# Residues of q and k formed in PSUM by TensorE with a minus-identity instead of by VectorE

**Profiler page.** The page is one execution under the profiler, slowest core; times in us unless marked ns, Lnnn a source line. Parts: engine busy times, 40 slices in busy tenths (PEclk is TensorE's granted clock), DMA queues, the critical chain, the costliest instruction groups (busy, mean ns, idle before and its releaser), DMA issues.

```text
span 605.6 us, 9810 instructions
## 1 busy us (share of the span) xinstructions
PE 499.8 (83%) x3574; PEld 379.8 (63%) x3589; DVE 383.4 (63%) x1021; ACT 222.8 (37%) x342; POOL 93.2 (15%) x257
## 2 busy tenths in 40 slices
PE   3006949889999898899998988999979869999783
PEld 1006713578888346687875546888864558889663
DVE  3205921475688648966887568858884578543766
ACT  2102248334300763754004736631037437420233
POOL 3000826100000550000003511000024300000000
PEclk9999979999999999999999999999999989999999
DMA  2474000012000000111000000210000000000000
GB/s 86 103 163 151 18 3 2 2 36 91 22 2 4 0 3 1 35 73 63 3 1 4 2 1 10 71 51 18 1 5 2 1 1 0 2 18 1 1 1 17
DMA packets 13891, 16.19 MB, mean 27 GB/s; under 512 B 1914, under 2 KB 12113, under 8 KB 13553
## 3 DMA queue, kind: packets, MB, share of 16 engines
q1 hardware_dynamic: 13840, 15.53, 8.6%
HBM read 12.32 MB, written 3.01 MB: 25 GB/s over the span
## 4 chain that ended last, share of the span: by engine, by line
PE 69%; DVE 14%; DMA 5%; ACT 5%; issue 3%; SPq 2%; POOL 0%; DVEq 0%; ACTq 0%; POOLq 0%
PE ps L865 15%; PE ps L713 7%; PE ps L715 7%; PE ps L714 7%; PE ps L797 6%; PE ps L755 5%; DMA kstack<-k_scr 4%; PE ps L777 4%; PE ps L742 3%; PE ps L948 2%; DVE negmax L1117 2%; PE ps L757 2%; DVE x L1085 2%; ACT hidT L562 2%; PE ps L922 1%
## 5 line engine op out<-in xcount | busy, mean ns | idle before, releaser
L562 ACT ACTIVATE hidT<-ps 128x1024 f32<-128x1024 f32 x80 | 78.0, 1031 | 152.4 <-PE ps L777 151.6
L1117 DVE TENSOR_REDUCE negmax<-ps 128x2 f32<-128x768 f32 (+3 forms) x88 | 97.7, 1126 | 45.2 <-PE ps L757 43.9
L865 PE MATMUL ps<-down,hidT 128*128 128x128 f32 x768 | 100.1, 279 | 0.8 <-DVE hidT L1218 0.8
L865 PEld LDWEIGHTS ps<-down,hidT 128*128 128x128 f32 x768 | 91.0, 192 | 5.7 <-DVE hidT L1218 1.3
L755 PE MATMUL ps<-kstack,qstack 96*128 96x128 bf16 (+3 forms) x256 | 60.5, 304 | 35.1 <-DMA kstack<-k_scr 33.6
L1218 DVE TENSOR_TENSOR hidT<-silu,ps 128x512 f32<-128x512 f32 x88 | 60.2, 684 | 38.1 <-PE ps L715 20.5
L588 ACT ACTIVATE silu<-ps 128x512 f32<-128x512 f32 x88 | 52.0, 596 | 61.7 <-PE ps L715 57.4
L713 PE MATMUL ps<-x_hi,up_hi 128*128 128x512 f32 x176 | 71.5, 407 | 1.3 <-DVE x_lo L1173 0.8
L714 PE MATMUL ps<-x_lo,up_hi 128*128 128x512 f32 x176 | 69.4, 394 | 0.0
L715 PE MATMUL ps<-x_hi,up_lo 128*128 128x512 f32 x176 | 69.4, 394 | 0.0
L480 POOL TENSOR_TENSOR carry<-carry 128x1 f32<-128x1 f32 x80 | 15.7, 196 | 293.8 <-ACT hidT L562 289.8
(11 more groups left out here) (179 smaller groups left out, 638.9 us busy)
## 6 DMA issues: line engine op xcount, KB each, us to landing
qstack<-q_scr SPq DMA_DIRECT2D x12, 384.0 KB
hidT<-in_L_ffn_w SPq DMA_DIRECT2D x2, 1408.0 KB, 24.3
q_scr<-qparts SPq DMA_DIRECT2D x12, 128.0 KB
down<-in_L_ffn_w SPq DMA_DIRECT2D x4, 320.0 KB, 4.6
kstack<-k_scr SPq DMA_DIRECT2D x4, 288.0 KB
xin<-in_L_attn_x SPq DMA_DIRECT2D x4, 256.0 KB, 3.6
out<-y SPq DMA_DIRECT2D x4, 256.0 KB, 2.3
f<-in_L_ffn_W SPq DMA_DIRECT2D x2, 256.0 KB, 4.5
```

The costliest lines, as they stand in the source:

```text
L562: sc.activation(probs[:, g % 2, u, :].rearrange("p (a n) -> p a n", a=2), ps[:, pair:pair + 2, :], ACT.Exp, scale=SCALE0).then_inc(act_exp, 1)
L865: last = mm(ps[:, DOWN_BANKS[t], cols(e)], hidT[:, EXPERT_TILES[e][j], cols(t)], down[:, e * (FULL + 1) + j, :], start=(e == 0 and j == 0) ...
L1117: ve.tensor_reduce(negmax[:, qt, h0:h0 + 2 * hn].rearrange("p (a h) -> p a h", a=2), ps[:, pair:pair + 2, 0:hn * n].rearrange("p a (h n) - ...
```

**Starting point.**

- device time, median of 3 runs: 609.25 us (609.12 to 610.44)
- span of the profiled execution: 605.6 us
- TensorE (PE) busy: 499.8 us, 83%
- VectorE (DVE) busy: 383.4 us, 63%
- ScalarE (ACT) busy: 222.8 us, 37%
- critical chain, by engine: PE 69%, DVE 14%, DMA 5%, ACT 5%
- VectorE's four residue operations of one seam (373.37, 374.04, 375.72, 376.32): 0.74, 0.73, 0.68, 0.67 us
- ScalarE's first part of q, of k (start): 0.69, 0.68 us
- consecutive 512-column products of the experts: start 0.23 us apart
- granted TensorE clock: 9 tenths or more in nearly all slices

**Reference program.**

```python
q = x @ Wq + bq
k = x @ Wk + bk
q = q.reshape(b, n, GROUPS, KV_HEADS, HEAD_DIM); q = jnp.transpose(q, (0, 2, 3, 1, 4))
k = k.reshape(b, n, KV_HEADS, HEAD_DIM)
q = q / scale
attn_logits = jnp.einsum('bghnd,bmhd->bghnm', q, k)      # float32
attn_logits = jnp.where(causal[None, None, None, :, :], attn_logits, NEG_INF)
attn = jax.nn.softmax(attn_logits, axis=-1)
...
# 4 experts: silu(x @ w1) * (x @ w3), then @ w2, mixed by the gate
# second layer: attention with one head of 64, then a network 128 -> 512 -> 128
```

**Change tried.** The residues are no longer computed by VectorE. The projections of q and k stay in their PSUM banks; once ScalarE has rounded a part, TensorE multiplies it by minus the identity and accumulates onto the same bank, which then holds the residue. ScalarE rounds the next part from PSUM, adding the bias as for the first. The pair of subtractions for q and k stands at two places of the seam, and both places wait until both parts of the stage are there. `part_rest` and its scratch `rest` in `silu` are gone; VectorE's `values_in` counts on a semaphore of its own.

```diff
-            gp.tensor_copy(ident_h[:], ident[:]).then_inc(w_pool, 1)
+            gp.tensor_copy(ident_h[:], ident[:])
+            gp.tensor_scalar(minus_h[:], ident[:], -1.0, 0.0, ALU.mult, ALU.add).then_inc(w_pool, 1)
...
# SyncE, restack
-                    sp.wait_ge(dve_qk, 2 * b + 1 + n)
+                    sp.wait_ge(act_part, 6 * b + 5 + n)
...
# ScalarE, part
-                    sc.activation(dst[:, a, :], src, ACT.Identity, bias=bias).then_inc(act_part, 1)
                 else:
-                    act.wait_ge(dve_part, 3 * b + 1 + which)
-                    sc.activation(dst[:, a, :], rest[which], ACT.Copy).then_inc(act_part, 1)
+                    act.wait_ge(pe_rest, 4 * b + 2 * a - 1 + which)
+                sc.activation(dst[:, a, :], src, ACT.Identity, bias=bias).then_inc(act_part, 1)
...
             act.wait_ge(w_dve, 1)
-            for a in range(2):
+            for a in range(PARTS):
                 for which in range(2):
                     part(0, which, a)
...
                     part(b + 1, 0, 1)
                     part(b + 1, 1, 1)
                 x1T_out(b)
+                if more:
+                    part(b + 1, 0, 2)
+                    part(b + 1, 1, 2)
                 if back:
                     hidden1_out(prev, 2)
                     hidden1_out(prev, 3)
                 for m in range(NM):
-                    if more and m in (1, 2):
-                        act.wait_ge(dve_qk, 2 * b + 2 + m)
                     silus(b, m)
...
# TensorE
+            def subtract_part(b, a):
+                pe.wait_ge(act_part, 6 * b + 2 * a + 2)
+                for dst, part in ((ps[:, 1, :], qparts), (ps[0:KV, 2, :], kparts)):
+                    n = part.shape[0]
+                    mm(dst, minus_h[0:n, 0:n], part[:, a, :], start=False, stop=True,
+                       skip_group_check=True).then_inc(pe_rest, 1)
...
# experts_up: W1 of m == 1 and W3 of m == 0 wait for the third parts (banks 2 and 1)
-                    pe.wait_ge(dve_part, 3 * b + 5)
+                    pe.wait_ge(act_part, 6 * b + 12)
...
+                elif m == 0 and more:
+                    pe.wait_ge(act_part, 6 * b + 11)
...
             project(0)
             project_qk(0)
             project_v(0)
+            subtract_part(0, 0)
+            subtract_part(0, 1)
...
                 transpose_z(b)
+                if more:
+                    subtract_part(b + 1, 0)
                 keep_clock(FILL[1], 0)
                 project_out(b)
...
                 transpose_x1(b)
                 if back:
                     hidden1(prev, 3)
+                if more:
+                    subtract_part(b + 1, 1)
                 keep_clock(FILL[3], 0)
...
# VectorE: part_rest is gone
-                if a == 1:
-                    ve.scalar_tensor_tensor(work, src, bias, dst[:, 0, :], ALU.add,
-                                            ALU.subtract).then_inc(dve_part, 1)
-                else:
-                    ve.tensor_tensor(dst[:, 2, :], work, dst[:, 1, :], ALU.subtract).then_inc(dve_qk, 1)
...
-                if more:
-                    part_rest(b + 1, 0, 1)
-                    part_rest(b + 1, 1, 1)
                 x1_lower(b)
                 if more:
                     values_in(b + 1)
-                    part_rest(b + 1, 0, 2)
-                    part_rest(b + 1, 1, 2)
```

More of the change, by code:

```diff
@@ L156, in build @@
         ident_h = sb("ident_h", [P, P], BF16)
+        minus_h = sb("minus_h", [P, P], BF16)
         future_h = sb("future_h", [P, 4, P], BF16)
@@ L213, in build @@
         silu = sb("silu", [P, 3, S])
-        rest = (silu[:, 1, :], silu[0:KV, 2, :])
         spare = sb("spare", [P, 3])
@@ L279, in build @@
         pool_mask = sem("pool_mask")
-        dve_part = sem("dve_part")
+        dve_v = sem("dve_v")
+        pe_rest = sem("pe_rest")
         act_part = sem("act_part")
-        dve_qk = sem("dve_qk")
         dve_max = sem("dve_max")
@@ L747, in scores_for_max @@
                 if j == 0:
+                    pe.wait_ge(dve_v, 1 * b + 1)
                     pe.wait_ge(qk_in, 16 * (PARTS + 1) * (b + 1))
@@ L788, in values @@
                     if g == 0:
-                        pe.wait_ge(dve_part, 3 * b + 3)
+                        pe.wait_ge(dve_v, 1 * b + 1)
                     elif g >= 2:
@@ L849, in experts_up @@
                     pe.wait_ge(dve_hid, NM * b + W3_BEFORE[m] + 1)
-                elif m < 2 and more:
-                    pe.wait_ge(dve_part, 3 * b + (4, 6)[m])
+                elif m == 0 and more:
+                    pe.wait_ge(act_part, 6 * b + 11)
+                elif m == 1 and more:
+                    pe.wait_ge(dve_v, 1 * b + 2)
                 elif m >= 2 and back:
@@ L1107, in values_in @@
                                  bv_r[:].rearrange("p (a h d) -> p a h d", a=1, h=H).to_broadcast([P, NT, H, HD]),
-                                 ALU.add).then_inc(dve_part, 1)
+                                 ALU.add).then_inc(dve_v, 1)
             def maxima(b, j):
@@ L1368, in _ @@
             dve.wait_ge(w_dve, 1)
-            part_rest(0, 0, 1)
-            part_rest(0, 1, 1)
-            part_rest(0, 0, 2)
             values_in(0)
-            part_rest(0, 1, 2)
             prepare()
```

**Effect.** The kernel now needs 1.4% more time.

The changed kernel took 618.27 us (median of 4 runs, 617.48 to 619.55) against 609.66 us before (4 runs), a ratio of 1.014 with a 95% interval of 1.012 to 1.0161: 8.6 us slower.

A forecast was written before the change was run, and what follows sets the result against it. The prediction took chains between engines, not VectorE, to bound the kernel where the change acts. 609.25 + 2.7 (start) + 5.0 (three seams) gave about 616.9 us; with some regained it said 616.3, within 612.6 to 619.0.

The forecast's parts named there:

- The step that VectorE's work was off the path: In the seams, VectorE's four removed operations (2.8 us per element) lay beside transposes and ScalarE's copy, so give nothing back.
- The start was put at 2.7 us: Before the first scores, residue products behind the V projection delay the last part to 19.5, stores from 16.76: 2.7 us.
- A product was put at 0.45 us: In the launch's start, at its low clock, each 512-column residue product on TensorE takes 0.45 us.
- A seam was put at 1.5 us for the second pair and 0.2 for the first: Between attention and experts: second pair waits for k's second part, 1.5 us; first pair adds 0.2; three seams 5.0 us.
- as had been allowed for: In the experts, some loss may be regained where they wait for VectorE's products: 616.3 instead of about 616.9 us.
- The forecast's way to no change: Experts' shortened VectorE waits swallow the seam, large loads hide the start: near 609 us; faster 0.04, within 0.2% 0.05.

**Why the prediction was right.**

The kernel became 8.6 us slower (609.66 to 618.27 us), where 616.3 with a range of 612.6 to 619.0 had been forecast. **The main cause is a new wait at one place of TensorE's fixed order:** in each of three seams between attention and experts, the second pair of minus-identity products stands right before the experts and waits for ScalarE's rounding of k's second part, 1.19 us in two seams and about 1.8 us in the first. Then the pair and its filler run, and the first expert product starts 1.78 us after its own operands are ready (386.55 against 384.77 us in the third seam). With the same operations moved to earlier places in the seams, and nothing else, the kernel took 613.77 us, a ratio to the kernel before of 1.0047 where the changed kernel has 1.014 and, timed again, 1.0155. That is 5.7 to 6.6 us of 610.

- *The step that VectorE's work was off the path* (2.8 us per sequence taken off, nothing gained) was right. With both the start and the seams mended, VectorE still had its residues taken away in three seams, and the kernel took 611.11 us against 610.19 before, ratio 1.0015 (0.9997 to 1.0032): no gain. What was left over in each seam, 0.26 to 0.33 us, is about what the first pair displaces, 0.36 us between the transposes and the out projection.

- *The start was put at 2.7 us, carried on by the chain through stores and stacked loads.* The mechanism was right: the stores were issued 2.89 us later (19.65 against 16.76), the first score product 3.70, and the large loads did not hide it. Two kernels that differ only in who forms the residues of the first sequence took 613.77 and 611.11 us, 2.66 us apart. That this meets the forecast so closely is partly luck. A product was put at 0.45 us; in some launches the two products of a pair started 0.54 us apart and in others 0.31, and the first score product came 3.1 to 4.6 us later in the three traces of the first kind, 2.0 in the two of the second. Which of the two a launch gets, the forecast had no term for.

- *A seam was put at 1.5 us for the second pair and 0.2 for the first, 5.0 us for three.* The mechanism was right, the size short in two ways. At full clock a seam lost 2.06 us: the first pair displaced the filler behind it by 0.62 us, not 0.46, since the two products start 0.32 us apart and not 0.23, which cost 0.36; the second pair the same, and ScalarE's rounding from PSUM took 0.66 us where it had taken 0.61 from SBUF, together 1.70. (The forecast's own terms add up to 377.20 us for the first expert product and to 5.1 us for three seams, not 377.15 and 5.0, which changes nothing.) About 0.34 us came back in the experts of two seams, as had been allowed for.

- *The term that was missing is the clock.* TensorE's empty wait was sometimes followed by half clock (granted 0.55 over the 4.8 us behind it): 3.44 us lost in the first seam of the changed kernel's profile, and about 5 us in each of two seams when it was profiled again, against 2.06 in the same kernel's seams at full clock. With filler products set into that wait, in front of the pair, the wait shrank to about 0.3 us, every seam of the one profile ran at full clock and lost 1.9 to 2.1 us, and the kernel took 616.13 us against 619.66 for the changed kernel beside it. Of these 3.5 us about 2 are left when launches with the same kind of start are compared. The Trainium skill (TensorE: Matmul & The Clock Gate, Part 1) says of the clock that "the default state is throttled, and activity releases the throttle"; the traces agree as far as they go: five of nine seams with the wait empty in front of the pair and its filler had half clock, none of three with filler in it.

- *The forecast's way to no change* had the experts' waits for VectorE swallow the seam. Those waits were 1.3 us for all four sequences together and fell to 0.1, too little to swallow three seams.

What stays open: the time of single runs varies by several us where the wait is left empty. In three profiles 2.0 to 2.4 us more were lost in the first attention at a lower granted clock (0.79 to 0.85 against 0.96), for which no run here shows a cause. With only the start put back the kernel took 619.75 us (616.16 to 622.2), no less than the changed kernel, with two of three seams at half clock; so the start's 2.66 us rests on the pair of kernels without the empty wait, and it mixes launches in which the start cost about 4 us with others in which it cost nothing clear. Why one seam falls to half clock and another does not, after waits of the same length, no run here settles. With filler and pair merely swapped a seam cost 1.2 to 1.4 us in the trace, but the four runs (615.31 to 621.4 us) were too far apart to show it in the time.

**What to carry to other kernels.**

Before work is moved to an engine that runs in fixed order, look for the place where its inputs come earliest, not for the place where the old engine had it: here the same four products cost some 2 us a seam with the second pair in front of the experts, and 0.3 us with it in a hole between earlier products and ScalarE's rounding moved up with it. An engine that is 63% busy may be relieved for nothing; ask of each operation taken away what waited for it. A wait on TensorE is priced at its length and, where it leaves TensorE empty, perhaps at the products behind it as well.

**What was not expected of the hardware.**

- A wait of only 1.2 us in front of the pair was followed by half clock in some seams and not in others: granted 0.55 over the next 4.8 us in seam 1 when the changed kernel was profiled a second time, 1.00 in the same seam the first time.
- The two bf16 products of a pair, 512 columns each with a weight load of its own, started 0.32 us apart at full clock, where the experts' products of 512 columns start 0.23 us apart; the second one's weight load shows 0.23 us of issue before it.
- The same pairs of products in the start came 0.54 us apart in three profiles and 0.31 in two, and with them the stores 2.9 or 1.7 to 1.8 us later than before the change.
